# Turned probability blocks through an HBM scratch tensor, and a new order of work on all engines

## The edit

`shuffle` is replaced by two functions. `send_blocks` writes a graph's whole `blocks` buffer into `moved`, a scratch tensor in HBM, with one DMA; `fetch_blocks` waits for it and reads `probt` back with four DMAs, one for each group of 32 partitions. Graph 1 of a group is fetched at the head of the next step. All engines get a new order: the last `down` of a group is in its own step, query_key 2 moves to the head of the next step, and the others follow; `UNITS` gives the banks to match.

```diff
-LAND = RPB * RPB * 16
+LAND = RPB * 16
-FIRST, EARLY, LATE = -2, 6, 2
+FIRST, EARLY, LATE = -2, 4, 2
...
+        moved = nc.dram_tensor("moved_blocks", (2, RPB, HD, RPB, BLK), F32, kind="Internal").ap()
...
-            def shuffle(step, off, b):
-                if not step.has(off):
-                    return
-                sp.wait_ge(blocks_ready, step.through(off, GB, b))
-                for i in range(RPB):
-                    for j in range(RPB):
-                        sp.dma_start(probt[j * HD:(j + 1) * HD, b % 2, i, :, :],
-                                     blocks[i * HD:(i + 1) * HD, b % 2, j, :, :]).then_inc(landed[b % 2], 16)
+            def send_blocks(step, off, b):
+                sp.wait_ge(blocks_ready, step.through(off, GB, b))
+                sp.dma_start(moved[b % 2].rearrange("i k j n -> (i k) (j n)"),
+                             blocks[:, b % 2, :, :, :].rearrange("p j h q -> p (j h q)")).then_inc(sent[b % 2], 16)
+            def fetch_blocks(step, off, b):
+                sp.wait_ge(sent[b % 2], step.through(off, 2, b // 2, 16))
+                for j in range(RPB):
+                    sp.dma_start(probt[j * HD:(j + 1) * HD, b % 2, :, :, :].rearrange("p i h q -> p i (h q)"),
+                                 moved[b % 2, :, :, j, :].rearrange("i k n -> k i n")).then_inc(landed[b % 2], 16)
...
             def body(step):                    # SyncE
+                fetch_blocks(step, -1, 1)
                 load_adj(step, 2)
-                store(step, -3, 3)
-                shuffle(step, -1, 2)
-                shuffle(step, -1, 3)
+                send_blocks(step, -1, 2)
+                fetch_blocks(step, -1, 2)
+                send_blocks(step, -1, 3)
+                fetch_blocks(step, -1, 3)
                 store(step, -2, 0)
+                send_blocks(step, 0, 0)
                 store(step, -2, 1)
-                shuffle(step, 0, 0)
+                load_x(step, 2)
                 store(step, -2, 2)
-                load_x(step, 2)
-                shuffle(step, 0, 1)
+                fetch_blocks(step, 0, 0)
+                send_blocks(step, 0, 1)
+                store(step, -2, 3)
```

More of the change, by code:

```diff
@@ L41 @@
 MASKED = -1e30
-LAND = RPB * RPB * 16
[L45 to L50, removed]
+LAND = RPB * 16
+UNITS = [("qk", 2, 0, 0), ("qk", 3, 0, 1), ("up", 0, -2, 2), ("mix", 0, -1, 3), ("up", 1, -2, 0),
[3 rows of a table added]
+         ("mix", 3, -1, 3), ("down", 0, -2, 2), ("proj", 3, -1, 3), ("down", 1, -2, 0), ("qk", 0, 1, 1),
+         ("down", 2, -2, 2), ("down", 3, -2, 0), ("nt", 0, -1, 1), ("qk", 1, 1, 2), ("nt", 1, -1, 0)]
 PLACE = {(kind, i): at for at, (kind, i, _, _) in enumerate(UNITS)}
 PER_GROUP = {"down": GB, "v": 2, "qk": 4, "up": FC, "xt": DC, "nt": DC, "mix": GB, "proj": GB}
-FIRST, EARLY, LATE = -2, 6, 2
+FIRST, EARLY, LATE = -2, 4, 2
 def bank_of(kind, i):
@@ L200, in gnn_block @@
         stored = [sem("stored0"), sem("stored1")]
+        sent = [sem("sent0"), sem("sent1")]
         landed = [sem("landed0"), sem("landed1")]
@@ L296, in shuffle @@
                 sp.wait_ge(blocks_ready, step.through(off, GB, b))
-                for i in range(RPB):
-                    for j in range(RPB):
-                        sp.dma_start(probt[j * HD:(j + 1) * HD, b % 2, i, :, :],
-                                     blocks[i * HD:(i + 1) * HD, b % 2, j, :, :]).then_inc(landed[b % 2], 16)
+                sp.dma_start(moved[b % 2].rearrange("i k j n -> (i k) (j n)"),
+                             blocks[:, b % 2, :, :, :].rearrange("p j h q -> p (j h q)")).then_inc(sent[b % 2], 16)
+            def fetch_blocks(step, off, b):
+                if not step.has(off):
+                    return
+                sp.wait_ge(sent[b % 2], step.through(off, 2, b // 2, 16))
+                for j in range(RPB):
+                    sp.dma_start(probt[j * HD:(j + 1) * HD, b % 2, :, :, :].rearrange("p i h q -> p i (h q)"),
+                                 moved[b % 2, :, :, j, :].rearrange("i k n -> k i n")).then_inc(landed[b % 2], 16)
             chunked = "(c p) n -> p c n"
@@ L522, in body @@
             def body(step):
+                query_key(step, 0, 2)
                 query_key(step, 0, 3)
+                up(step, -2, 0)
                 mix(step, -1, 0)
-                down(step, -3, 3)
+                up(step, -2, 1)
                 score(step, 0, 0)
-                up(step, -2, 0)
+                up(step, -2, 2)
                 project_out(step, -1, 0)
-                up(step, -2, 1)
+                up(step, -2, 3)
                 mix(step, -1, 1)
-                up(step, -2, 2)
-                up(step, -2, 3)
                 up(step, -2, 4)
+                values(step, 0, 0)
                 up(step, -2, 5)
                 project_out(step, -1, 1)
-                values(step, 0, 0)
+                up(step, -2, 6)
                 mix(step, -1, 2)
+                values(step, 0, 1)
+                up(step, -2, 7)
+                project_out(step, -1, 2)
                 score(step, 0, 1)
-                up(step, -2, 6)
-                project_out(step, -1, 2)
-                up(step, -2, 7)
+                flip(step, 1, "xt", 0)
+                flip(step, 1, "xt", 1)
                 mix(step, -1, 3)
-                values(step, 0, 1)
+                down(step, -2, 0)
+                project_out(step, -1, 3)
+                down(step, -2, 1)
                 score(step, 0, 2)
[L545 to L549, removed]
+                query_key(step, 1, 0)
                 down(step, -2, 2)
-                query_key(step, 1, 0)
+                down(step, -2, 3)
+                flip(step, -1, "nt", 0)
                 query_key(step, 1, 1)
-                query_key(step, 1, 2)
-                flip(step, -1, "nt", 0)
                 flip(step, -1, "nt", 1)
@@ L659, in body @@
                 flip_hi(step, -2, "nt", 1)
-                exponential(step, -1, 2, 1)
+                query_key_copy(step, 0, 2)
+                query_key_copy(step, 0, 3)
+                exponential(step, -1, 3, 0)
+                exponential(step, -1, 3, 1)
                 attn_hi(step, -1, 0)
-                query_key_copy(step, 0, 3)
-                exponential(step, -1, 3, 1)
-                exponential(step, -1, 3, 0)
                 gelu(step, -2, 0)
                 hidden_hi(step, -2, 0)
-                attn_hi(step, -1, 1)
                 gelu(step, -2, 1)
@@ L672, in body @@
                 hidden_hi(step, -2, 2)
+                attn_hi(step, -1, 1)
                 gelu(step, -2, 4)
+                values_copy(step, 0, 0)
                 hidden_hi(step, -2, 3)
@@ L676, in body @@
                 hidden_hi(step, -2, 4)
+                attn_hi(step, -1, 2)
+                gelu(step, -2, 6)
                 hidden_hi(step, -2, 5)
-                values_copy(step, 0, 0)
-                attn_hi(step, -1, 2)
-                exponential(step, 0, 0, 1)
[L681 to L688, removed]
+                hidden_hi(step, -2, 6)
+                values_copy(step, 0, 1)
+                gelu(step, -2, 7)
+                exponential(step, 0, 0, 0)
+                attn_hi(step, -1, 3)
+                hidden_hi(step, -2, 7)
+                flip_hi(step, 1, "xt", 0)
+                flip_hi(step, 1, "xt", 1)
+                exponential(step, 0, 0, 1)
+                exponential(step, 0, 1, 0)
                 exponential(step, 0, 1, 1)
-                exponential(step, 0, 1, 0)
-                flip_hi(step, 1, "xt", 1)
                 query_key_copy(step, 1, 0)
+                exponential(step, 0, 2, 0)
+                flip_hi(step, -1, "nt", 0)
+                exponential(step, 0, 2, 1)
                 query_key_copy(step, 1, 1)
-                query_key_copy(step, 1, 2)
-                flip_hi(step, -1, "nt", 0)
-                exponential(step, 0, 2, 0)
                 if not step.steady and step.n == 0:
@@ L901, in body @@
                 add_edges(step, -1, 3)
+                flip_lo(step, -2, "nt", 1)
                 maximum(step, -1, 3)
-                flip_lo(step, -2, "nt", 1)
-                invert(step, -1, 2)
+                stats1(step, 1)
+                turn_blocks(step, -1, 2)
                 attn_lo(step, -1, 0)
-                stats1(step, 1)
-                result(step, -3, 3)
+                invert(step, -1, 3)
+                add_edges(step, 0, 0)
                 residual(step, -1, 0)
-                invert(step, -1, 3)
@@ L910, in body @@
-                turn_blocks(step, -1, 2)
-                add_edges(step, 0, 0)
                 hidden_lo(step, -2, 0)
+                hidden_lo(step, -2, 1)
+                turn_blocks(step, -1, 3)
+                hidden_lo(step, -2, 2)
                 attn_lo(step, -1, 1)
-                turn_blocks(step, -1, 3)
-                hidden_lo(step, -2, 1)
-                hidden_lo(step, -2, 2)
+                maximum(step, 0, 0)
```

(40 more changed lines are left out.)

## What the kernel has to compute

```python
def _L0_gnn_ref(x, adj_matrix, edge_attr_matrix, ...):     # called with adj for both matrices
    b, s, d = x.shape                                      # 128, 128, 256
    nx = _ln(x, ln1_g, ln1_b)
    q = (nx @ wq + bq).reshape(b, s, H, HD).transpose(0, 2, 1, 3)
    k = (nx @ wk + bk).reshape(b, s, H, HD).transpose(0, 2, 1, 3)
    v = (nx @ wv + bv).reshape(b, s, H, HD).transpose(0, 2, 1, 3)
    bias = jnp.where(adj_matrix > 0, 0.1 * edge_attr_matrix * adjf, -jnp.inf)[:, None]
    scores = jnp.einsum('bhqd,bhkd->bhqk', q, k) / np.sqrt(HD) + bias
    attn = jax.nn.softmax(scores, axis=-1)
    out = jnp.einsum('bhqk,bhkd->bhqd', attn, v)
    out = out.transpose(0, 2, 1, 3).reshape(b, s, d)
    x1 = x + (out @ wo + bo)
    n2 = _ln(x1, ln2_g, ln2_b)
    mlp = jax.nn.gelu(n2 @ w1 + b1, approximate=False) @ w2 + b2   # 256 -> 1024 -> 256
    return x1 + mlp
```

## Baseline

| | |
|---|---|
| time, median of 3 | 1980.41 us (1977.6 to 1981.12) |
| profiled execution, its own time | 1975.85 us |
| its span | 1974.1 us, 35182 instructions |
| mean granted TensorE clock | 0.889 of full speed |
| TensorE busy, matmul | 1528.4 us (77%) |
| VectorE busy | 1161.4 us (59%) |
| ScalarE busy | 1114.1 us (56%) |
| GpSimd busy | 722.8 us (37%) |
| chain that ended last, by engine | SyncE's queue 62%, TensorE 13%, issue 10%, VectorE 8%, DMA 3%, GpSimd 2% |
| chain that ended last, by line | SPq L299 59%, PE L354 4%, landing of `probt` 3% |
| DMA queue 1 | 153360 packets, 112.61 MB, 20.2% of 16 engines' span |

### One profiled run, no edit

One profiled execution on the slowest core, in us unless ns is written; L12 is line 12 of the kernel. 1 busy time (PEld: TensorE's weight loads), 2 busy tenths in 40 slices (PEclk: granted clock), 3 DMA queues, 4 the chain that ended last, 5 costly groups with the idle time before them and its releaser, 6 DMA issues.

```text
span 1974.1 us, 35182 instructions
## 1 busy us (share of the span) xinstructions
PE 1528.4 (77%) x11580; PEld 1288.1 (65%) x11580; DVE 1161.4 (59%) x2130; ACT 1114.1 (56%) x3140; POOL 722.8 (37%) x552
## 2 busy tenths in 40 slices
PE   6468778788778788778788778788778788778777
PEld 5347667667666666667667666667667666666667
DVE  4466656566565566565566565566565566565553
ACT  3355555565555565655565555565555565655542
POOL 4244432244332344332344332344332344332320
PEclk8589888888899898988898898898898898898889
DMA  3222211222112222112222111222112222111110
GB/s 110 57 59 60 58 53 49 62 67 59 51 48 59 63 65 60 53 46 60 63 66 57 53 49 56 64 66 58 53 47 58 64 65 59 52 47 55 49 50 26
DMA packets 153413, 113.29 MB, mean 57 GB/s; under 512 B 36112, under 2 KB 153104, under 8 KB 153360
## 3 DMA queue, kind: packets, MB, share of 16 engines
q1 hardware_dynamic: 153360, 112.61, 20.2%
HBM read 28.58 MB, written 16.78 MB: 23 GB/s over the span
## 4 chain that ended last, share of the span: by engine, by line
SPq 62%; PE 13%; issue 10%; DVE 8%; DMA 3%; POOL 2%; ACT 1%; DVEq 0%; POOLq 0%; ACTq 0%
SPq L299 59%; PE work L354 4%; DMA probt<-wa_raw 3%; PE work L356 3%; PE work L355 3%; DVE wa_raw L793 2%; DVE hid_parts L886 2%; POOL rstd L982 2%; PE work L430 2%; PE area L410 2%; SPq L291 1%; DVE st L821 1%; DVE res L897 1%; SPq L282 1%; SPq L273 1%
## 5 line engine op out<-in xcount | busy, mean ns | idle before, releaser
L588 ACT ACTIVATE soft<-soft,nmax 128x128 f32<-128x128 f32 x1024 | 396.5, 392 | 5.5 <-DVE nmax L773 4.8
L979 POOL TENSOR_TENSOR ve<-mv,eps 128x4 f32<-128x4 f32 x64 | 12.9, 202 | 1038.5 <-DVE mv L830 922.9
L430 PE MATMUL work<-probt,vals 128*32 128x128 f32 x2048 | 108.2, 342 | 302.6 <-DMA probt<-wa_raw 302.5
L354 PE MATMUL work<-w_hi,hid_parts 128*128 128x256 f32 x1024 | 302.6, 296 | 4.0 <-DVE res L897 3.0
L994 POOL TENSOR_TENSOR soft<-soft,rinv 128x1024 f32<-128x1024 f32 x128 | 242.8, 1897 | 157.3 <-DVE rinv L783 157.3
L598 ACT ACTIVATE at_hi<-work 128x256 fp32r<-128x256 f32 x128 | 49.1, 383 | 441.5 <-PE work L430 441.5
L430 PEld LDWEIGHTS work<-probt,vals 128*32 128x32 f32 x2048 | 64.5, 130 | 353.4 <-issue 346.2
L355 PE MATMUL work<-w_lo,hid_parts 128*128 128x256 f32 x1024 | 291.2, 284 | 0.0
L356 PE MATMUL work<-w_hi,hid_parts 128*128 128x256 f32 x1024 | 290.7, 284 | 0.0
L802 DVE TENSOR_TENSOR at_lo<-work,at_hi 128x256 fp32r<-128x256 f32 x128 | 54.0, 422 | 361.1 <-ACT at_hi L598 360.9
L886 DVE TENSOR_TENSOR hid_parts<-late_memory,hid_parts 128x512 fp32r<-128x512 f32 x256 | 223.0, 892 | 69.3 <-ACT hid_parts L656 69.3
(11 more groups left out here) (90 smaller groups left out, 3724.2 us busy)
## 6 DMA issues: line engine op xcount, KB each, us to landing
probt<-wa_raw SPq DMA_DIRECT2D x2048, 32.0 KB, 1.9
xin<-in_x SPq DMA_DIRECT2D x32, 512.0 KB, 3.6
out<-res SPq DMA_DIRECT2D x128, 128.0 KB, 1.8
adj_in<-in_adj SPq DMA_DIRECT2D x32, 256.0 KB, 2.8
res<-in_L_gnn_w SPq DMA_DIRECT2D x1, 1024.0 KB, 10.3
late_memory<-in_L_gnn_w SPq DMA_DIRECT2D x1, 1024.0 KB, 11.9
wa_raw<-in_L_gnn_wq SPq DMA_DIRECT2D x1, 256.0 KB, 3.8
wa_raw<-in_L_gnn_wk SPq DMA_DIRECT2D x1, 256.0 KB, 6.1
```

The lines of the kernel that those rows point to most:

```text
L354: pe.matmul(o, lhs_hi, rhs_hi, start=first, stop=False)
L430: mm = pe.matmul(mixed[g * HD:(g + 1) * HD, c * P:(c + 1) * P], vals[:, par, b, c * RPB + g, :], probt[:, b % 2, :, g * DC + c, :], start= ...
L588: a = act.activation(soft[:, b % 2, h, :], soft[:, b % 2, h, :], ACT.Exp, bias=nmax[:, b % 2, h:h + 1], accum_out=rsum[:, b % 2, h:h + 1])
```

## Timing with the edit

Faster: a run takes 20.0% less time than it did.

The changed kernel takes 1583.88 us (median of 4, 1580.99 to 1585.73) against 1979.01 us for the kernel before: a ratio of 0.8002, with a 95% interval of 0.7986 to 0.8018, or 20% less time.

A forecast was written before the change was run, and what follows sets the result against it. It took SyncE's queue issuing turned blocks as the bound: 61.7 - 8.5 (`probt`) - 1 (nt) - 1.5 (clock) + 2 (new waits) = 52.7 us a group, times 32 and a few us: 1690 us, range 1600 to 1790 us.

The forecast's parts named there:

- What bounds the kernel: SyncE's queue, through the turned blocks: 32 small DMAs take 20.16 us, some 40 of a group's 61.7 us.
- The wait for `probt`: TensorE's wait for the turned blocks, 302.5 us or 9.5 us a group; 8.5 us a group expected to go.
- the room that the new order leaves before the mix: The order gives each graph far more than 8.5 us before its mix, so nearly all the `probt` wait goes.
- The wait for `nt_lo`: TensorE's wait for nhat's second turned chunk, low half: falls about 1 us a group, VectorE putting no maximum ahead.
- The clock: TensorE: fewer pauses mean less time at the lower clock, taken as 1.5 us a group.
- New waits: Between TensorE and ScalarE or VectorE, each busy some 35 us a group in a shorter step: 2 us added.
- The sum: Per group, 61.7 - 8.5 - 1 - 1.5 + 2 = 52.7 us; times 32 and a few us, 1690 us.
- The round trip: Turned block to mix through HBM: about 8.5 us in place of 12.0, queue held about half as long.
- The way to the other side: HBM round trip lands so late that the `probt` wait grows 2 us a group: 2040 us; slower given 0.05.

## Review

### Why the prediction was wrong

The main cause of the measured outcome is the number of DMAs that SyncE's queue had to issue. With the new route alone, in the old order, the kernel took 1580.4 us, and with the new order alone, on the old route, 1986.2 us, against 1978 to 1980 us before and 1583.9 us with both. Sixteen small DMAs a graph hold the queue for 10 us, 40 us of the 59.4 us that a group of four graphs gets. The rest of the loop (mixing the last graph, its projection and norm, up to turning the next group's first block) stood in series with it, as the chain of before shows (start us, us; L430 is `mix`, L793 is `turn_blocks`):

```profile
1037.52 1.83 DMA probt<-wa_raw
1039.48 1.08 PE work L430 x16
...
1048.98 1.03 POOL rstd L982
...
1053.69 1.25 DVE wa_raw L793
1054.95 0.52 SPq L299
```

From the group's last issue, at 1037.52, to the next group's first, at 1054.95, are 17.4 us without an issue of a turned block, most of the 19.0 us that a group's 59.4 us leave beside its 40.4 us of issues. Cutting the count to eight, with direct copies that leave out the exchange between groups of partitions, gave 1583.8 us; twelve gave 1728.6 us. With eight or fewer, TensorE sets the pace: it has 64% of the chain with eight and 62% in the changed kernel, where it is busy for 89% of the span.

The prediction was 1690 us with a range of 1600 to 1790 us; the measured 1583.9 us lies below it. Point by point, in us a group of 32:

- **What bounds the kernel, right.** It named the queue's issue time. The run with only the order changed, whose chain is still 60% that one line, and the runs with fewer DMAs show it. The 61.7 us that it gave a group are the span by 32, with filling and draining in them; two loads of x lie 59.4 us apart.
- **The wait for `probt`, 8.5 expected to go of 9.5.** It fell from 302.5 to 3.3 us, which is 9.4: 0.9 too little. The prediction gave the room that the new order leaves before the mix as its reason. That room wasn't needed: with the route alone, in the old order, the wait was 7.5 us.
- **The wait for `nt_lo`, 1 expected.** It fell from 103.3 to 79.4 us, which is 0.7; this one comes from the order, since with the route alone it stayed at 103.3.
- **The clock, 1.5 expected. This step failed.** That fewer pauses mean less time at the lower clock was right, the size was not. TensorE's busy time fell by 112.4 us, 3.5 a group, with the granted clock going from 0.889 to 0.953. The term was 2.0 a group too small, 64 us over 32 groups, and this is most of the 106 us by which the forecast missed. It was guessed from one pair of matmuls, 0.39 and 0.63 us, and the stretches behind the pauses were never added up: in 60 us of before, 3 us stretches with a clock of 0.51, 0.50, 0.50 and 0.69 stand behind the three longest pauses, and two of those were waits for `probt`. Busy time times clock is nearly the same in both kernels (1528.4 x 0.889 = 1359, 1416.0 x 0.953 = 1349), so the same work ran with more of it at 2.4 GHz. The order isn't the cause: with the route alone TensorE was busy for 1418.4 us at 0.945, with the order alone for 1551.7 us at 0.881. No run changed the clock and nothing else; that the pauses bring it down is read from the traces, which show the fall behind the long ones, and from the runs with 16, 12, 8 and 4 DMAs, whose clocks go 0.889, 0.932, 0.936, 0.943 (executions of one kernel differ by up to 0.01).
- **New waits, 2 expected.** The largest is 47.8 us, 1.5 a group, for a bank that `res` frees. It came with the order and is in the run of the order alone (47.4 us); with the route alone it is 2.6 us. So it is a price of the order and not of the shorter step, as the prediction had it. With four direct copies a graph the new order was 0.5% slower than the old one (1583.0 and 1575.0 us).
- **The sum.** -9.4 - 0.7 - 3.5 + 1.5 and smaller changes of idle time give 391.4 / 32 = 12.2 in place of 9.0.
- **The round trip, 8.5 us a graph.** The trace shows about 7 us. The 512 KB write landed after 2.7 us, not 3.6, and four reads were issued in 1.74 us, not 2.5; the reads landed after 2.9 us, not 1.8. The prediction had the queue held for about half of the time before; it was 4.4 us in place of 10.1, of which 2.1 us were issues. It didn't matter: the four direct copies, with no HBM trip, took 1583.0 us in the new order and 1575.0 us in the old.
- **The way to the other side,** a late landing of the round trip, didn't happen: 3.3 us of waits for it in the whole span.

The Trainium skill, page "TensorE: Matmul & The Clock Gate", section "Part 1: The HAM clock gate", gives two states of the clock, 1.2 and 2.4 GHz; the trace agrees, with stretches at 0.50 and at 1.00.

### What to carry to other kernels

Price a queue's issue time before its transfers: where one engine issues many small DMAs in series with compute, count issues times the time of one, and test by making fewer and larger ones of the same bytes. Expect a knee: once the queue is off the chain, fewer issues buy little (from twelve to eight DMAs a graph 145 us, from eight to four 9 us), and a detour through HBM that makes larger transfers possible is nearly free there. When a change removes pauses from TensorE, add to the removed waits the matmuls behind each pause that ran at 1.2 GHz, read from the granted clock in short stretches; here the busy time that went was 40% of the idle time that went (112.4 and 279.0 us). And test a new order of work by itself: here it gave nothing with the queue on the chain and cost 0.5% with it off.

### What was unexpected of the hardware

A read from HBM of 128 KB into 32 partitions took SyncE's queue 0.44 us to issue (four in 1.74 us), where the SBUF to SBUF copies of 32 KB into 32 partitions took 0.63 us each (32 in 20.16 us), and those of 64 KB hardly another time:

```profile
965.21 10.20 SPq L300 DMA_DIRECT2D probt<-wa_raw  x16
```

This row is from the timeline of the kernel with eight a graph, 0.64 us each. Nor is it the size or the count, as four direct copies of 128 KB took about as long for each, 0.61 us:

```profile
899.79 2.42 SPq L299 DMA_DIRECT2D probt<-wa_raw  x4
```

Whether the source or the access pattern makes the difference wasn't tried.

Not every pause of TensorE was followed by the lower clock. In the same group of before, one of 1.38 us for `probt`, at 1029 us, was followed by a clock of 1.00:

```profile
1027.00:1030.00 3.00, 1.62 (x29) 1.25 (x27) 1.79 (x4) 1.22 (x3) 0.00 (x0) 1.00 0.19 51
1030.00:1033.00 3.00, 3.00 (x32) 2.58 (x30) 1.71 (x5) 2.84 (x9) 0.00 (x0) 1.00 0.18 48
```
